# ZCA whitening over GroupNorm: the Gram matrix from 32x32 blocks turned by VectorE, in four column tiles, and the solve on one matrix of 16 rows

## The diff under test

y is turned by VectorE in blocks of 32x32 into SBUF, eight instructions a group of 24 or 26 blocks' width each, in place of TensorE's turns into PSUM. With the half words the copies of ScalarE and VectorE are gone. Each unit of 32 columns of turned y is multiplied by itself in fp32 into one of four quarters (32 partitions each) of the Gram bank: 98 units a tile, 196 products a group. A tile's rows are now ordered sample by channel. The solve keeps its matrices in one tile of 16 rows, with one product where there were two in seven hops, two where there were three in seven more, and six where there were three in the covariance's hop. The ring has 13 slots of one tile each, a group is loaded two groups ahead instead of three, and the apply products have four PSUM banks instead of three.

```diff
...
-RING = 7
+RING = 13
...
-SPLIT = 784
-SPLIT_TILE = HW // SPLIT
-SPLITS = TILES * SPLIT_TILE
+NORM = 784
+NORM_TILE = HW // NORM
+NORMS = TILES * NORM_TILE
+
+UNIT = 32
+TURN_UNITS = (26, 24, 24, 24)
+TURN_TILE = len(TURN_UNITS)
+TURNS = TILES * TURN_TILE
+TURN_START = [sum(TURN_UNITS[:b]) for b in range(TURN_TILE + 1)]
+TURN_RING = 3
 APPLY = 448
 APPLY_TILE = HW // APPLY
 APPLY_CHUNKS = TILES * APPLY_TILE
 
-PIECE_CHUNKS = ((2, 1, 2, 1, 1), (1, 2, 1, 2, 1))
+PIECE_CHUNKS = ((2, 2, 2, 1), (2, 2, 2, 1))
 PIECE_TILE = len(PIECE_CHUNKS[0])
...
-QUAD_AT = [9 + 2 * q for q in range(QUADS)]
-COPY_LAG, LOW_LAG, GRAM_LAG = 1, 2, 4
-GRAM_READ_AT = QUAD_AT[-1] + GRAM_LAG + 1
-HOP_AT = [GRAM_READ_AT, GRAM_READ_AT + 1] + [GRAM_READ_AT + 2 + (5 * k) // 4 for k in range(HOPS - 2)]
-READ_LAG = 0
+TURN_AT = [7 + 3 * b for b in range(TURNS)]
+GRAM_LAG = 2
+GRAM_READ_AT = TURN_AT[-1] + GRAM_LAG + 1
+HOP_AT = [GRAM_READ_AT, GRAM_READ_AT + 1] + [GRAM_READ_AT + 2 + (9 * k) // 8 for k in range(HOPS - 2)]
 APPLY_AT = [HOP_AT[-1] + 2 + 2 * c for c in range(APPLY_CHUNKS)]
 FINISH_LAG = 1
 FIRST_LOADS = 2
-LOAD_AHEAD = 3
+LOAD_AHEAD = 2
...
-    ch, part = p // 2, p % 2
-    g_smp, g_chan = np.arange(64) % 32 // GN, np.arange(64) // 32 * GN + np.arange(64) % GN
-    put("gmask", (g_smp[ch][:, None] == g_smp[None]) * np.where(part == 1, 1.0, 2.0)[:, None]
-        / (N * HW * Y_SCALE ** 2))
-    put("sel", g_chan[ch][:, None] == np.arange(CG)[None])
+    of4 = np.arange(UNIT) // CG
+    put("gmask", (of4[p % UNIT][:, None] == of4[None]) / (N * HW * Y_SCALE ** 2))
+    zero = np.zeros((P, CG))
+    put("sel", np.concatenate([zero, chan[:, None] == np.arange(CG)[None], zero], 1))
...
-        ring = sb("ring", [P, RING, TILES, HW])
-        hl_t = sb("hl_t", [P, 3, 4 * P, 2], F16)
+        ring = sb("ring", [P, RING, HW])
+        y_t = sb("y_t", [P, TURN_RING, max(TURN_UNITS) * UNIT])
...
-        pp = sb("pp", [CG, 2 * CG])
-        yuz = sb("yuz", [CG, 3 * CG])
+        pp = sb("pp", [2 * CG, 2 * CG])
+        st = sb("st", [2 * CG, 4 * CG])
...
-        ps_apply = ps("ps_apply", [P, 3, 512])
-        ps_turn = ps("ps_turn", [P, 2, 512])
+        ps_apply = ps("ps_apply", [P, 4, 512])
...
+        s_first = ps_small[0:2 * CG, 32:48]
+        s_m = ps_small[0:2 * CG, 48:64]
+        s_st = ps_small[0:2 * CG, 64:96]
...
+        x_dram = x.rearrange("(s q n) (g c) h w -> g s q n c (h w)", s=TILES, q=4, c=CG)
+        out_dram = out.rearrange("(s a n) (g c) h w -> g s a n c (h w)", s=TILES, a=2, c=CG)
...
+        def slot(g, s):
+            return (TILES * g + s) % RING
+
+        def uses(g, s):
+
+            return (TILES * g + s) // RING + 1
...
+                if uses(g, s) > 1 and m == 0:
+                    wait_apart(pool, out_stored[slot(g, s)], 32 * (uses(g, s) - 1))
+                for q in (m, m + 2):
+                    pool.dma_start(ring[32 * q:32 * (q + 1), slot(g, s), :],
+                                   x_dram[g, s, q]).then_inc(x_landed[slot(g, s)], 16)
...
-            def low_words(g, q):
-                dve.wait_ge(high_ready, QUADS * g + q + 1)
-                rows, cols = (P, 4 * P) if q < QUADS - 1 else (REST, TILES * P)
-                hl = hl_t[0:rows, q % 3, 0:cols]
-                nc.vector.tensor_tensor(hl[:, :, 0], ps_turn[0:rows, q % 2, 0:cols], hl[:, :, 1],
-                                        ALU.subtract).then_inc(low_ready, 1)
+            def turn(g, t):
+                s, b = divmod(t, TURN_TILE)
+                lo, hi = UNIT * TURN_START[b], UNIT * TURN_START[b + 1]
+                n = TURNS * g + t
+                dve.wait_ge(y_ready, NORMS * g + NORM_TILE * s + (hi - 1) // NORM + 1)
+                if n >= TURN_RING:
+                    wait_apart(dve, gram_done, n - TURN_RING + 1)
+                nc.vector.transpose(y_t[:, n % TURN_RING, 0:hi - lo], ring[:, slot(g, s), lo:hi]).then_inc(turned, 1)
 
             def gram_masked_blocks(g):
-                dve.wait_ge(gram_done, QUADS * (g + 1))
-                nc.vector.tensor_tensor(g_masked[:], ps_gram[:, 0:64], k_("gmask"),
+                dve.wait_ge(gram_done, TURNS * (g + 1))
+                nc.vector.tensor_tensor(g_masked[:], ps_gram[:, 0:UNIT], k_("gmask"),
                                         ALU.mult).then_inc(gram_masked, 1)
...
+                    blocks = st[:, CG:3 * CG]
+                    nc.vector.scalar_tensor_tensor(out=blocks, in0=s_first, scalar=0.5 / TRACE,
+                                                   in1=k_("eps", 2 * CG), op0=ALU.mult, op1=ALU.add).then_inc(cov_copied, 1)
+                    nc.vector.scalar_tensor_tensor(out=cov[:], in0=s_first[0:CG, 0:CG], scalar=0.5 / TRACE,
+                                                   in1=k_("eps", CG)[:, 0:CG], op0=ALU.mult, op1=ALU.add)
                     dve.wait_ge(cov_copied, g + 1)
-                    nc.vector.scalar_tensor_tensor(out=pp[:].rearrange("p (a b) -> p a b", a=2), in0=y2,
-                                                   scalar=POLY[0][1],
-                                                   in1=ai[:, 0:2 * CG].rearrange("p (a b) -> p a b", a=2),
+                    nc.vector.scalar_tensor_tensor(out=pp[:], in0=blocks, scalar=POLY[0][1], in1=ai[:, 0:2 * CG],
                                                    op0=ALU.mult, op1=ALU.add).then_inc(solve_read, 1)
...
-            def high_words(g, q):
-                act.wait_ge(turned, QUADS * g + q + 1)
-                n = QUADS * g + q
-                before = q - 3 if q >= 3 else max(b for b in range(QUADS) if b % 3 == q % 3) - QUADS
-                if n >= 3 and QUADS * g + before >= 0:
-                    act.wait_ge(gram_done, QUADS * g + before + 1)
-                rows, cols = (P, 4 * P) if q < QUADS - 1 else (REST, TILES * P)
-                nc.scalar.copy(hl_t[0:rows, q % 3, 0:cols, 1], ps_turn[0:rows, q % 2, 0:cols]).then_inc(high_ready, 1)
...
-            def turn(g, q):
-                s = min(q // QT, TILES - 1)
-                end = min((q - s * QT + 1) * 4 * P, HW) if q < QUADS - 1 else HW
-                n = QUADS * g + q
-                if n >= 2:
-
-                    wait_apart(pe, low_ready, n - 1 if q >= 1 else n)
-                pe.wait_ge(y_ready, SPLITS * g + SPLIT_TILE * s + (end - 1) // SPLIT + 1)
-                for b in range(4 if q < QUADS - 1 else TILES):
-                    if q < QUADS - 1:
-                        t, px, rows = s, (q % QT * 4 + b) * P, P
-                    else:
-                        t, px, rows = b, HW - REST, REST
-
-                    cols = ps_turn[0:rows, q % 2, b * P:(b + 1) * P].rearrange("p (m a r) -> p a m r", a=2, m=2)
-                    ins = nc.tensor.transpose(cols, ring[:, g % RING, t, px:px + rows], k_("ident"))
-                ins.then_inc(turned, 1)
-
-            def gram(g, q):
-                pe.wait_ge(low_ready, QUADS * g + q + 1)
-                if q == 0 and g > 0:
+            def gram(g, t):
+                b = t % TURN_TILE
+                n = TURNS * g + t
+                pe.wait_ge(turned, n + 1)
+                if t == 0 and g > 0:
                     pe.wait_ge(gram_masked, g)
-                full = q < QUADS - 1
-                rows, blocks = (P, 4) if full else (REST, TILES)
-                for b in range(blocks):
-                    for m in range(2):
-                        pair = hl_t[0:rows, q % 3, b * P + m * HALF:b * P + (m + 1) * HALF]
-                        first = q == 0 and b == 0 and m == 0
-                        last = not full and b == blocks - 1 and m == 1
-                        ins = product(ps_gram[:, 0:64], pair.rearrange("p c k -> p (c k)"), pair[:, :, 1],
-                                      start=first, stop=last)
+                for u in range(TURN_UNITS[b]):
+
+                    at = (u + TURN_START[b]) % 4 * UNIT
+                    quarter = ps_gram[at:at + UNIT, 0:UNIT]
+                    unit = y_t[:, n % TURN_RING, u * UNIT:(u + 1) * UNIT]
+                    ins = product(quarter, unit, unit, start=t == 0 and u < 4,
+                                  stop=t == TURNS - 1 and u >= TURN_UNITS[b] - 4)
                 ins.then_inc(gram_done, 1)
...
-                y, u, z = yuz[:, 0:CG], yuz[:, CG:2 * CG], yuz[:, 2 * CG:]
-                p_, pt = pp[:, 0:CG], pp[:, CG:]
+                straight, turned_, z = st[:, 0:2 * CG], st[:, 2 * CG:], st[0:CG, 3 * CG:]
...
-                    product(s_cov, k_("sel"), g_red[:], True, False)
-                    product(s_cov, g_red[:], k_("sel"), False, False)
-                    ins = product(s_cov, mu[0:1, 0:CG], mu[0:1, CG:], False, True)
+
+                    sel = k_("sel")
+                    for c in range(2):
+                        rows, to = slice(CG * (1 - c), CG * (3 - c)), s_first[:, c * CG:(c + 1) * CG]
+                        product(to, sel[:, rows], g_pad[:, CG:2 * CG], True, False)
```

(114 more changed lines are left out.)

36 lines of the change are left out of this document (10 added, 26 removed).

## The program it belongs to

```python
def _gn(v, G=32, eps=1e-05):
    g = v.reshape(B_, G, C_ // G, H_, W_)
    m, s = mean(g, (2, 3, 4)), var(g, (2, 3, 4))
    return ((g - m) / sqrt(s + eps)).reshape(v.shape)

def _zca_forward(x, weight, bias, groups=16):
    xf = transpose(x, (1, 0, 2, 3)).reshape(C, M)      # M = N*H*W
    xc = xf - mean(xf, axis=1, keepdims=True)
    xg = xc.reshape(G, c, M)                            # c = 8
    cov = einsum('gim,gjm->gij', xg, xg) / M + EPS * eye(c)
    e, v = eigh(cov)
    proj = einsum('gik,gk,gjk->gij', v, rsqrt(e), v)
    xw = einsum('gij,gjm->gim', proj, xg).reshape(C, M)
    return transpose((xw * weight + bias).reshape(C, N, H, W), (1, 0, 2, 3))

x = x + _zca_forward(_gn(x), weight, bias)
```

## Baseline

| | |
|---|---|
| device time, median of 3 runs | 553.38 us (548.27 to 560.82) |
| the profiled execution's own time, its span | 553.38 us, 551.6 us |
| PE (matmul) busy | 455.2 us, 83% of the span, 4324 instructions |
| PEld (weight load) busy | 311.7 us, 57%, 4324 |
| DVE busy | 346.1 us, 63%, 932 |
| ACT busy | 278.1 us, 50%, 593 |
| POOL busy | 213.0 us, 39%, 324 |
| mean granted TensorE clock, share of full speed | 0.959 |
| moved by DMA | 103.98 MB, mean 189 GB/s |

### One profiled run, no edit

How to read it: one execution, slowest core, us unless ns; L and a number is a source line. 1 busy time by engine, 2 the same in 40 slices (tenths; PEclk the granted TensorE clock), 3 DMA queues, 4 the chain that set the end, 5 groups by cost and what they waited for, 6 DMA issues and landing times.

```text
span 551.6 us, 11518 instructions
## 1 busy us (share of the span) xinstructions
PE 455.2 (83%) x4324; PEld 311.7 (57%) x4324; DVE 346.1 (63%) x932; ACT 278.1 (50%) x593; POOL 213.0 (39%) x324
## 2 busy tenths in 40 slices
PE   1277888888888889888888889888888888988883
PEld 0176756566665656566665656566665656565331
DVE  1897676767667676767667685867667676534000
ACT  0153335555546555555556556555555556555252
POOL 9369081451709072542609081533615060600000
PEclk9996579999999999999999999999999999999698
DMA  7975246293856749293847648292944444343558
GB/s 278 422 265 161 76 133 183 60 355 91 322 147 231 239 134 320 51 362 79 335 128 259 211 159 308 66 341 71 351 110 119 118 118 118 98 116 79 134 144 250
DMA packets 15990, 103.98 MB, mean 189 GB/s; under 512 B 7488, under 2 KB 7488, under 8 KB 7872
## 3 DMA queue, kind: packets, MB, share of 16 engines
q1 hardware_dynamic: 5696, 51.84, 31.5%
q0 software_dynamic: 10240, 51.40, 26.7%
HBM read 51.84 MB, written 51.38 MB: 187 GB/s over the span
## 4 chain that ended last, share of the span: by engine, by line
PE 79%; DVE 9%; issue 4%; ACT 4%; DMA 1%; POOL 1%; ACTq 0%; DVEq 0%; POOLq 0%
PE ps_apply L553 38%; PE ps_turn L570 17%; PE ps_small L553 14%; PE ps_gram L553 9%; DVE bn L338 2%; PE ps_stat L553 2%; ACT yuz L508 2%; DVE mv L344 2%; DMA ring<-in_x_dram 1%; DVE hl_t L384 1%; DVE yuz L393 1%; ACT zx L508 1%; ACT ring L502 1%; DVE pp L419 1%; DVE g_masked L389 1%
## 5 line engine op out<-in xcount | busy, mean ns | idle before, releaser
L553 PE MATMUL ps_apply<-ring,a_mat 128*128 128x448 f32 x448 | 230.1, 599 | 1.7 <-ACT ring L502 1.1
L292 POOL TENSOR_SCALAR ring<-ring,y_mul,y_add 128x784 f32<-128x784 f32 x128 | 128.0, 1005 | 267.9 <-DVE y_add L377 266.6
L491 ACT CAST hl_t<-ps_turn 128x512 f16<-128x512 f32 (+1 forms) x208 | 146.2, 703 | 69.9 <-PE ps_turn L570 69.8
L384 DVE TENSOR_TENSOR hl_t<-ps_turn,hl_t 128x512 f16<-128x512 f32 (+1 forms) x208 | 146.5, 704 | 30.8 <-ACT hl_t L491 26.2
L570 PEld LDWEIGHTS ps_turn<-cst,ring 128*128 128x128 f32 (+1 forms) x800 | 102.8, 146 | 85.7 <-issue 76.4
L338 DVE BATCH_NORM_STATS2 bn<-ring 128x6 f32<-128x448 f32 x224 | 134.5, 605 | 11.2 <-DMA ring<-in_x_dram 11.2
L570 PE MATMUL ps_turn<-cst,ring 128*128 128x128 f32 (+1 forms) x800 | 130.2, 286 | 6.2 <-DVE hl_t L384 3.2
L502 ACT ACTIVATE ring<-ps_apply,fin_add 128x448 f32<-128x448 f32 (+1 forms) x160 | 123.9, 777 | 11.4 <-PE ps_apply L553 11.2
L553 PEld LDWEIGHTS ps_gram<-hl_t 128*128 128x128 f16 (+1 forms) x1600 | 78.2, 100 | 14.9 <-DVE hl_t L384 7.4
L553 PE MATMUL ps_gram<-hl_t 128*128 128x64 f16 (+1 forms) x1600 | 85.2, 196 | 1.3 <-DVE hl_t L384 1.3
L419 DVE SCALAR_TENSOR_TENSOR pp<-ps_small,cst 8x16 f32<-8x16 f32 x112 | 18.2, 162 | 99.1 <-PE ps_small L553 99.1
(11 more groups left out here) (61 smaller groups left out, 201.4 us busy)
## 6 DMA issues: line engine op xcount, KB each, us to landing
ring<-in_x_dram POOLq DMA_DIRECT2D x128, 392.0 KB, 7.1
out_dram<-ring SPq DMA_DIRECT2D x62, 784.0 KB, 7.9
out_dram<-ring SPq DMA_DIRECT2D x2, 448.0 KB, 7.0
out_dram<-ring SPq DMA_DIRECT2D x2, 336.0 KB, 5.5
cst<-const_dram SPq DMA_DIRECT2D x1, 444.0 KB
wb<-in_L_conv_weight_dram SPq DMA_DIRECT2D x1, 0.5 KB
wb<-in_L_conv_bias_dram SPq DMA_DIRECT2D x1, 0.5 KB
```

The source lines that it names most:

```text
L292: nc.gpsimd.tensor_scalar(y, y, y_mul[:, g, s:s + 1], y_add[:, g, s:s + 1], ALU.mult, ALU.add).then_inc(y_ready, 1)
L384: nc.vector.tensor_tensor(hl[:, :, 0], ps_turn[0:rows, q % 2, 0:cols], hl[:, :, 1], ALU.subtract).then_inc(low_ready, 1)
L491: nc.scalar.copy(hl_t[0:rows, q % 3, 0:cols, 1], ps_turn[0:rows, q % 2, 0:cols]).then_inc(high_ready, 1)
L553: return nc.tensor.matmul(out_, lhsT, rhs, start=start, stop=stop, skip_group_check=True)
```

## A guess before measuring

TensorE was taken to set the pace: 552 us less 69 for turns and Gram products, less 10 for the shorter solve, plus 16 for round trips gave 489 us; predicted 490 us, 8 times in 10 between 460 and 580 us.

## Timing with the edit

The edit cost 3.3% of the run time.

| | before | after |
|---|---|---|
| device time, median of 12 runs | 551.04 us (547.73 to 560.82) | 572.79 us (565.31 to 592.71) |
| ratio, with its 95% interval | | 1.0333 (1.0281 to 1.0384) |
| profiled execution, its span | 553.38 us, 551.6 us | 578.50 us, 576.9 us |
| mean granted TensorE clock | 0.959 | 0.869 |

The kernel became 3.3% slower. Executions fall into a faster and a slower part, the ratio is taken over the faster ones, and the profiled execution of the changed kernel is in the slower part.

The account below looks back on a forecast made before the run.

Parts of the forecast that it names:

- TensorE sets the pace: Where the change acts, PE carries most of the chain; ps_turn and ps_gram together hold 26% of 551.6 us, 143 us.
- VectorE stays below it: VectorE loses low words, 146.5 us, gains transposes, 136 us in all; stays near its present load, below TensorE.
- The 196 Gram products cost 4.7 us a group: TensorE's fp32 Gram products, between 2.9 and 11.8 us a group, replace 9.0 us: 4.3 us saved, 69 us in all.
- The solve is shorter: On TensorE the solve loses 14 products a group and gains three: 0.66 us a group, 10 us in all saved.
- its steps that wait alone: About eight slots of a group hold only a hop, so more round trips are waited out: 1 us a group, 16 us.
- 552 - 69 - 10 + 16 = 489 us: Whole kernel: 552 less 69 for turns and Gram, less 10 for the solve, plus 16 for waited-out round trips.
- The ring and the order of loads: Loads: 13 half-group slots are as deep as seven groups for this order of loads; given no time.
- The strongest way to the other side: Gram products in different column tiles run serially, 30 ns a record, 11.8 us a group: 603 us at worst; slower overall 0.24.
- the charge for waits: The 16 us for added round trips in the 603 us sum; without them the prediction said nearer 580 us.

Follow-up runs that it names:

- fillers in the thin stretches alone: The changed kernel plus products nobody reads, placed where TensorE waits anyway (behind hops, ahead of the statistics' products); 580.51 us median.

## Looking back

### Why the prediction was wrong

The prediction was 490 us with a 0.65 chance of faster; the kernel went from 551.04 to 572.79 us, ratio 1.0333 (1.0281 to 1.0384). The time lies inside the range of 460 to 580 us, but on the other side.

The main cause of the outcome is the pace of TensorE's instructions: the change made many more of them and packed them densely. The records of matmuls rose from 4324 to 7844, with as many weight loads, and the Gram products come in bursts of 24 products (96 instructions) in 0.56 us. A group took 27.0 to 27.7 us where the clock was full, and up to 37.2 us elsewhere; 15 groups took 470.3 us instead of 416 (15 times 27.7). By an estimate from the groups' times the low clock cost 47 us of this and the stops themselves 17 us. With half as many Gram products of twice the width, and the mask that goes with them, no stop was left, the low clock between the first and the last group fell to 23 us, and the kernel took 551.89 us, although the Gram products themselves became dearer.

The Trainium skill, "Runtime: NRT & Kernel Launch", section "Instruction fetch mechanics", has instructions fetched in blocks of 16 KiB, 256 instructions; the 62 packets of 1.02 MB in the instruction queue agree. The same section says that this fetch is hidden behind the pace at which instructions are issued; here it was not, as stops of up to 5.4 us show.

Point by point:

- *TensorE sets the pace, and VectorE stays below it.* Right. VectorE fell from 346.1 to 316.3 us busy, and its transposes took 125.6 us against an estimate of 136.
- *The 196 Gram products cost 4.7 us a group, by good but incomplete overlap of the column tiles.* Right in mechanism and size: 24 products took 0.56 us, so 196 take 4.6 us. With the order of tiles changed so that neighbours share a tile, 24 products took 1.33 us and the kernel 610.14 us.
- *The solve is shorter; its steps that wait alone cost 1 us a group.* Close on the wait: with the full clock TensorE stood idle for 4.0 to 4.5 us of a group (27.00 less 22.97, 27.70 less 23.21), against 3.8 before (31.00 less 27.24 in a window of one group's length). What the shorter solve saves was not measured apart.
- *552 - 69 - 10 + 16 = 489 us.* This step failed, by what it left out. It saves 3.9 us a group, and undisturbed groups did save 3.0 to 3.9 us (27.0 to 27.7 us instead of 30.7 to 30.9). But it took the price of an instruction from rows in which four or six records follow each other (8 or 12 instructions with their weight loads), and put the fetch of 784 instructions a group for the Gram products at nothing: the stops came in their place. It also took every other product at its old duration, though those durations hold at the full clock only: the apply products went from 599 to 693 ns a record.
- *The ring and the order of loads get no time.* Half right. The depth costs nothing visible: GpSimd, which issues the loads, never waited for a free slot. But the new cut of the transfers, which came with the new order of rows, does: the stretch from the last group's apply products (counted from the VectorE instruction just ahead of them) to the end grew from 22.6 to 36.4 us, as stores of eight samples by eight channels kept the DMA engines half busy. Stored in one transfer of sixteen samples, that stretch was 22.9 us. The first group's normalisation constants also came at 32.4 us instead of 23.4, because loads landed late; loading in halves left it at 33.4 us. This loss did not reach the first group's apply products, counted likewise at 70.2 us against 71.2: from the constants to there the program has fewer slots, and it took 37.8 us instead of 47.8.
- *The strongest way to the other side was serial products, 580 to 603 us.* The time came out near it, for another reason: the products did overlap. (Without the charge for waits that sum gives 587 us, not 580.)

On the stores, the Trainium skill, "DMA: Bandwidth & Descriptors", section "Why a DMA increments its semaphore by 16 and not by 1", says that a transfer runs on the largest number of engines up to 16 that divides the outermost dimension of both its sides. The half-busy engines with eight samples outermost, and the nearly fully busy ones with sixteen, agree. The loads with eight samples outermost instead of four were no faster, so this rule does not explain them.

Wide products, fillers in TensorE's waits and stores of sixteen samples together took 531.09 us, 0.9618 times the kernel before (0.9549 to 0.9686). Of the 42 us that this lies above the forecast, the wide products' dearer batch (0.85 us instead of 0.56 for 24 units of 32 columns) is the part known: with the wide products alone a group took 28.9 us at the full clock, 1.2 to 1.9 us more than 27.0 to 27.7, by estimate 19 to 30 us in 16 groups. The rest is not apportioned. How much of the low clock belongs to the stops and how much to the thin stretches is settled only roughly: fillers in the thin stretches alone took the low clock from 151 to 75 us, and what was left between the groups lay in or just behind stops. A gain in time from the fillers alone is not shown (560.87 to 591.51 us, the changed kernel 565.31 to 592.71), as the stops inside Gram batches grew from 17.9 to 27.9 us.

Two things stay open. Why a block of instructions comes up to 5.4 us late was not tried apart: the stops inside Gram batches grew from 17.9 to 30.1 us, with TensorE's instructions unchanged, when only the cut of the transfers was changed, so the data transfers may have a part in it. And why the loads land late was not tried beyond the one other cut.

### What to carry to other kernels

When a change replaces few large products by many small ones, count the instructions as well as the columns: a burst that is cheap in a short stretch can outrun the fetch, and its stops cost again in the clock that falls behind them, here by estimate more than the stops themselves. Wider products that compute twice as much as is needed can be the faster ones (551.89 us instead of 572.79). And when rows are put in another order, look again at which dimension is outermost in each transfer.

### What was not expected of the hardware

- A stop for instructions lasted up to 5.4 us, and each of the eleven ended 1.2 to 1.6 us after the end of a packet of the instruction queue; the packets themselves took 0.88 to 2.48 us.
- A microsecond at the lower clock cost about 0.31 us of a group's time (an estimate, fitted over 14 groups of the changed kernel; three more traces with the same Gram products give 0.32 to 0.35 us).
- Products of 128x32 in changing column tiles cost 11.7 ns a record (0.56 us for 48), in the same tile 27.7 ns (1.33 us for 48). Products of 128x64 in two tiles cost 35 ns a record (0.85 us for 24).
- In the first 30 us of the changed kernel a row of 12544 bytes took 854 ns on average to load, against 493 ns before, with the loads' packets filling 84% and 86% of the 16 engines' time; a transfer has 32 rows in both, but of four samples by eight channels instead of eight by four. Loaded as eight samples by eight channels, a row took 946 ns.
